# An eight-core decoder layer kernel: the set-up in a new order, lag-angle rows on GpSimd, FiLM rows later, softplus in two halves

### What is the reference?

```python
# 1. selective scan: d_inner 512, 16 states, 128 steps, for every sequence
xz = einsum(x, in_proj_w); xc, z = split(xz)
xs = silu(conv4(xc) + conv_b)
dt, Bm, Cm = split(einsum(xs, x_proj_w), [64, 80])
dt = softplus(einsum(dt, dt_proj_w) + dt_proj_b)
h[t] = exp(dt * A) * h[t - 1] + dt * Bm * xs        # per channel and state
y = (einsum(h, Cm) + D * xs) * silu(z)
x = layernorm(x + einsum(y, out_proj_w))
# 2. top-32 cross-attention to ctx, FiLM, a diagonal state-space convolution, FiLM, an MLP
scores = Q @ K.T / sqrt(32);  attn = mean over 4 heads of softmax(top 32)
c_t = (attn @ V)
scale_in, shift_in = split(c_t @ W_film_in + b_film_in)
K[d, l] = 2 * sum_n Re(dC[n] * exp(dt[d] * (A_re + 1j * A_im) * l))   # data-free: weights alone
y = s4d(FiLM(layernorm(x)), K);  y = FiLM(y);  x = x + y;  x = layernorm(x + mlp(...))
# 3. nine small MLPs per token, the best by a score (argmax) is taken, then layernorms
```

### What was edited?

- The lag angles' 16 rows are made by POOL; DVE takes them up by eights, and rounds them.
- The three DVE operations on each of the two folded FiLM weights move out of the set-up, to scan units 17 and 20 of block 0, and their store and re-load to a later place; their buffers move with them.
- ACT makes the late magnitudes ahead of the convolutions, sines 0 and 1 behind the second copy, and the silu of z (`sj`), the sines of the gains and the exponential of A_log behind the softplus. The softplus's exponential and logarithm (`se`, `sl`) are cut in halves of two channel groups, so DVE can start on the first half.
- DVE does two of the four convolutions, then the gains' first angles, then the other two.
- The gains of the taps are spread over units 0 to 13, the early loads at the last block are ordered anew, and the tail's wait for its constants stands in front of their first users instead of ahead of the whole tail.
- The tables of places for all four blocks, the tail's lists and its PSUM banks are drawn anew (not shown in full).

```diff
@@ -42,9 +42,10 @@
 LEAD = 2
 PAIRS = 3
 SCALED = 3
-GAINS_AT = (0, 1, 2, 3, 4, 5, 6, 7)
+GAINS_AT = (0, 1, 3, 5, 7, 9, 11, 13)
 TAPS_AT = (7, 12, 14)
-EARLY_LOADS_AT = (0, 1, 2, 4)
+FILM_ROWS_AT, FILM_STORE_AT = (17, 20), 7
+EARLY_LOADS_AT = (0, 2, 3, 4)
 AHEAD_A, AHEAD_P = 1, 2
 XIN_AT = 7
 BY_ACT = 3
@@ -111,74 +112,74 @@
 FIRST = dict(
     pe=["xc0", "xc1", "xc2", "xc3", "xp", "bt", "dt0", "dt1", "dt2", "dt3", "z0", "z1", "z2", "z3", "uT0", "uT1",
         "uT2", "uT3"],
-    act=["xc0", "xc1", "xc2", "xc3", "si", "xp", "bt", "dt0", "dt1", "dt2", "dt3", "z0", "z1", "z2", "z3", "sj",
-         "se", "sl", "uT0", "uT1", "uT2", "uT3"],
+    act=["xc0", "xc1", "xc2", "xc3", "si", "xp", "bt", "dt0", "dt1", "dt2", "dt3", "se0", "z0", "se1", "z1", "z2",
+         "sl0", "z3", "sl1", "uT0", "uT1", "sj", "uT2", "uT3"],
     dve=["xc0", "xc1", "xc2", "xc3", "sr0", "sr1", "sr2", "sr3", "sd0", "sd1", "sd2", "sd3"],
     pool=["sp0", "sp1", "sp2", "sp3"],
 )
 
 AT = [
     dict(
...
@@ -461,7 +463,9 @@
     def wait_done(self, eng):
 
         eng.wait_ge(self.powered, 1)
-        eng.wait_ge(self.film_ld, 16 * 7)
+        eng.wait_ge(self.mags, self.NR + self.NG + 1)
+        eng.wait_ge(self.film_sb, 4)
+        eng.wait_ge(self.bias_row, 3)
 
 
 
@@ -492,16 +496,15 @@
 
 
 
-    def film_rows(self, dve):
-        dve.wait_ge(self.film_ld, 16 * 5)
+    def film_rows(self, dve, part):
+        rows, v = ((P, self.fold0), (CT2 + 1, self.fold1))[part]
+        scale, shift, half_x = v[0:rows, 0:D], v[0:rows, D:2 * D], self.half_x
+        dve.wait_ge(self.film_ld, 16 * self.FILM_LOADS)
         dve.wait_ge(self.film_sb, 4)
         dve.wait_ge(self.bias_row, 3)
-        gb, half_x = self.gb, self.half_x
-        for rows, v in ((P, self.fold0), (CT2 + 1, self.fold1)):
-            scale, shift = v[0:rows, 0:D], v[0:rows, D:2 * D]
-            self.link(dve, dve.tensor_tensor(half_x[0:rows], scale, gb[0:rows, D:2 * D], ALU.mult))
-            self.link(dve, dve.tensor_tensor(shift, shift, half_x[0:rows], ALU.add))
-            dve.tensor_tensor(scale, scale, gb[0:rows, 0:D], ALU.mult).then_inc(self.gained, 1)
+        self.link(dve, dve.tensor_tensor(half_x[0:rows], scale, self.gb[1][0:rows], ALU.mult))
+        self.link(dve, dve.tensor_tensor(shift, shift, half_x[0:rows], ALU.add))
+        dve.tensor_tensor(scale, scale, self.gb[0][0:rows], ALU.mult).then_inc(self.gained, 1)
 
     def powers(self, dve):
         dve.wait_ge(self.mags, self.NR)
@@ -537,7 +540,8 @@
         for dst, src in (
             (self.wv, i_["wv"]), (self.wf, i_["wf"]), (self.brow, i_["film_b"]),
             (self.gate, i_["wide"][0:1, NW - 1:NW].to_broadcast([P, 1])),
-            (self.gb, i_["wide"][0:1, 0:2 * D].to_broadcast([P, 2 * D])),
+            (self.gb[0], i_["wide"][0:1, 0:D].to_broadcast([P, D])),
+            (self.gb[1], i_["wide"][0:1, D:2 * D].to_broadcast([P, D])),
         ):
             sp.dma_start(dst, src).then_inc(self.film_ld, 16)
 
@@ -620,18 +624,30 @@
                 (self.gain_re, late, [ph[:, 0:1]] * NG),
                 (self.gain_im, late, [ph[:, 1:2]] * NG))[n]
 
-    def angles(self, dve, n):
+    def lag_rows(self, pool, done):
+        pool.wait_ge(self.dve_step, 1)
+        pool.wait_ge(self.consts, 6)
+        table, steps, phase = self.tables_at(1)
+        for e, step in enumerate(steps):
+            a = pool.tensor_scalar(table[:, e], self.b, float(step), phase[e], ALU.mult, ALU.add)
+            if e % self.TURNED == self.TURNED - 1:
+                a.then_inc(done, 1)
+
+    def angles(self, dve, n, rows_done=None):
 
         table, steps, phase = self.tables_at(n)
-        if n < 2:
+        if n == 0:
             for e, step in enumerate(steps):
                 last = dve.tensor_scalar(table[:, e], self.b, float(step), phase[e], ALU.mult, ALU.add)
             self.link(dve, last)
         else:
-            dve.wait_ge(self.rowed, n - 1)
             dve.wait_ge(self.angled, n)
+            if n > 1:
+                dve.wait_ge(self.rowed, n - 1)
         for at in range(0, len(steps), self.TURNED):
             rows = min(self.TURNED, len(steps) - at)
+            if rows_done:
+                dve.wait_ge(rows_done, 5 + at // self.TURNED + 1)
             self.link(dve, dve.tensor_scalar(self.turns[:, 0:rows], table[:, at:at + rows], self.MAGIC, -self.MAGIC,
                                              ALU.add, ALU.add))
             whole, part = (v.rearrange("p e d -> p (e d)") for v in (self.turns[:, 0:rows], table[:, at:at + rows]))
@@ -1211,16 +1228,19 @@
                     .then_inc(S["vabs"], 1)
                 act.activation(dt[par][:, c], tile_ps(name, it), ACT.Relu, bias=vec[:, V_DTB + c:V_DTB + c + 1])\
                     .then_inc(S["vrelu"], 1)
-            elif name == "se":
-
-                need(act, "vabs", i, C)
-                act.activation(small, small, ACT.Exp, scale=-1.0).then_inc(S["vexp"], 1)
-                need(act, "vexp", i, 1)
+            elif name[:2] == "se":
+
+                half = slice(2 * c, 2 * c + 2)
+                need(act, "vabs", i, 2 * c + 2)
+                act.activation(small[:, half], small[:, half], ACT.Exp, scale=-1.0).then_inc(S["vexp"], 1)
+                need(act, "vexp", i, c + 1)
                 need(act, "bx", i - 2, C * NS)
-                act.activation(uT[par], small, ACT.Copy, scale=-1.0, bias=-1.0).then_inc(S["w1"], 1)
-            elif name == "sl":
-                need(act, "rest", i, C)
-                act.activation(uT[par], uT[par], ACT.Ln, scale=-1.0).then_inc(S["vln"], 1)
+                act.activation(uT[par][:, half], small[:, half], ACT.Copy, scale=-1.0, bias=-1.0)\
+                    .then_inc(S["w1"], 1)
+            elif name[:2] == "sl":
+                half = slice(2 * c, 2 * c + 2)
+                need(act, "rest", i, 2 * c + 2)
+                act.activation(uT[par][:, half], uT[par][:, half], ACT.Ln, scale=-1.0).then_inc(S["vln"], 1)
             elif name == "x1":
                 need(act, "nb1", i, 1)
                 need(act, "res", i, 2)
@@ -1323,12 +1343,12 @@
                        .then_inc(S["tap" if s < 3 else "conv"], 1)
             elif name[:2] == "sr":
 
-                need(dve, "w1", i, 1)
+                need(dve, "w1", i, c // 2 + 1)
                 dve.scalar_tensor_tensor(out=small[:, c], in0=uT[par][:, c], scalar=1.0, in1=small[:, c], op0=ALU.add,
                                          op1=ALU.add).then_inc(S["rest"], 1)
             elif name[:2] == "sd":
 
-                need(dve, "vln", i, 1)
+                need(dve, "vln", i, c // 2 + 1)
                 need(dve, "rest", i, c + 1)
                 dve.tensor_tensor(small[:, c], small[:, c], uT[par][:, c], ALU.add).then_inc(S["vsum"], 1)
                 need(dve, "vsum", i, c + 1)
@@ -1574,18 +1594,18 @@
             def load_early(part):
 
                 if part == 0:
-                    need_all(sp, ("scan", NB - 2, C * NS), ("su_a", NB - 2, C * NS // 2), ("su_p", NB - 2, C * NS // 2),
-                             ("bx", NB - 2, C * NS))
-                    sp.dma_start(sh.w1, i_["w1"]).then_inc(sh.w1e_ld, 16)
-                elif part == 1:
                     need_all(sp, ("in_mm", NB - 1, 8), ("xp_mm", NB - 1, 1), ("dt_mm", NB - 1, C), ("st_xa", 0, 32))
                     sp.dma_start(sh.fo0, wf_d[0:P, 2 * D:MOD]).then_inc(sh.w3_ld, 16)
                     sp.dma_start(sh.fo1, wf_d[P:CTX + 1, 2 * D:MOD]).then_inc(sh.w3_ld, 16)
                     sp.dma_start(sh.ya0, xa_d[0:P, bass.ts(0, T)]).then_inc(S["g_xa"], 16)
                     sp.dma_start(sh.ya1[0:CT2], xa_d[P:CTX, bass.ts(0, T)]).then_inc(S["g_xa"], 16)
-                elif part == 2:
+                elif part == 1:
                     need_all(sp, ("nsum", NB - 2, C * NS), ("st_xin", 0, 16), ("st_x1", 0, 16))
                     sp.dma_start(sh.xt0, xin_d[:, 0:G, :]).then_inc(ld_y[0], 16)
+                elif part == 2:
+                    need_all(sp, ("scan", NB - 2, C * NS), ("su_a", NB - 2, C * NS // 2), ("su_p", NB - 2, C * NS // 2),
+                             ("bx", NB - 2, C * NS))
+                    sp.dma_start(sh.w1, i_["w1"]).then_inc(sh.w1e_ld, 16)
                     sp.dma_start(sh.x1_0, x1_d[:, 0:G, :]).then_inc(ld_x1[0], 16)
                 else:
                     need_all(sp, ("yg", NB - 2, C))
@@ -1600,6 +1620,8 @@
                         for q in range(setup.QS):
                             if v == 2 + (3 * q + TAPS_AT[2]) // 4:
                                 setup.store_taps(sp, q)
+                    if not back and v == FILM_STORE_AT:
+                        setup.store_film(sp)
                     if v == 1 and older:
                         store_rest(sp, i - 2)
                     if v == 1 and i == 1:
@@ -1633,7 +1655,6 @@
             store_bc(0)
             need(sp, "in_mm", 0, 8)
             load_xT(1)
-            setup.store_film(sp)
             setup.wait_done(sp)
```

(73 more changed lines are left out.)

94 lines of the change are left out of this document (36 added, 58 removed), and 72 rows, old and new, of tables (BANKS_AT, act, dve, pe).

### Where does the old version spend its time?

How to read it: one execution, slowest core, us unless ns; L and a number is a source line. 1 busy time by engine, 2 the same in 40 slices (tenths; PEclk the granted TensorE clock), 3 DMA queues, 4 the chain that set the end, 5 groups by cost and what they waited for, 6 DMA issues and landing times. The chain is left out here.

```text
span 975.2 us, 14763 instructions; the slowest of 8 cores (959.3 to 975.2 us)
## 1 busy us (share of the span) xinstructions
PE 842.7 (86%) x4638; PEld 582.5 (60%) x4638; DVE 736.2 (75%) x1803; ACT 642.6 (66%) x1223; POOL 556.3 (57%) x630
## 2 busy tenths in 40 slices
PE   2845998769999679999778889999899999999994
PEld 0313777657856557666666667678554656645763
DVE  7858975798787998759999558899553688365564
ACT  5668779988996977689977838698215554124231
POOL 1004785999675598758679569488535302234332
PEclk9875999889996889999978989999999999999997
DMA  6022133323134114123311833142150000000001
GB/s 200 14 78 65 46 84 80 99 66 109 44 109 106 44 44 119 44 63 108 86 46 44 222 117 89 34 116 65 53 153 0 1 1 1 11 1 12 12 12 43
DMA packets 23353, 64.43 MB, mean 66 GB/s; under 512 B 4391, under 2 KB 5864, under 8 KB 22764
## 3 DMA queue, kind: packets, MB, share of 16 engines
q1 hardware_dynamic: 23276, 63.49, 23.8%
HBM read 54.57 MB, written 8.92 MB: 65 GB/s over the span
## 5 line engine op out<-in xcount | busy, mean ns | idle before, releaser
L1833 POOL TENSOR_TENSOR arena<-arena 128x512 f32<-128x512 f32 x256 | 335.8, 1323 | 92.5 <-DVE arena L1777 77.2
L1777 DVE TENSOR_TENSOR_SCAN arena<-arena,psum 128x512 f32<-128x512 f32 x256 | 301.8, 1205 | 50.4 <-ACT arena L1727 25.0
L1656 PE MATMUL psum<-arena 128*128 128x128 f32 x1024 | 174.7, 298 | 37.4 <-ACT arena L1717 19.2
L1656 PEld LDWEIGHTS psum<-arena 128*128 128x128 f32 x1024 | 130.8, 153 | 93.6 <-issue 48.8
L1727 ACT ACTIVATE arena<-arena 128x508 f32<-128x508 f32 x256 | 176.2, 715 | 3.2 <-DVE arena L1777 3.1
L1717 ACT ACTIVATE arena<-arena 128x256 f32<-128x256 f32 x384 | 166.3, 500 | 15.2 <-PE psum L1656 13.6
L1677 PE MATMUL psum<-arena 128*128 128x128 f32 x1024 | 167.3, 290 | 0.0
L1677 PEld LDWEIGHTS psum<-arena 128*128 128x128 f32 x1024 | 132.7, 152 | 1.6 <-issue 1.6
L1840 POOL TENSOR_TENSOR arena<-arena 128x256 f32<-128x256 f32 x128 | 84.5, 661 | 9.9 <-PE psum L1656 9.9
L2424 POOL TENSOR_SCALAR arena<-arena 128x2 f32<-128x2 f32 x38 | 9.0, 237 | 120.5 <-DVE arena L2298 119.6
L1002 PE MATMUL psum<-arena 128*128 128x512 f32 x64 | 36.4, 705 | 20.1 <-DMA arena<-in_vec_dram 12.0
(11 more groups left out here) (266 smaller groups left out, 1531.1 us busy)
## 6 DMA issues: line engine op xcount, KB each, us to landing
arena<-bc_scratch SPq DMA_DIRECT2D x64, 512.0 KB, 4.6
arena<-in_xT_dram SPq DMA_DIRECT2D x4, 512.0 KB, 5.7
bc_scratch<-arena SPq DMA_DIRECT2D x8, 256.0 KB
arena<-in_x_dram SPq DMA_DIRECT2D x4, 512.0 KB, 6.9
arena<-in_w_dram SPq DMA_DIRECT2D x2, 1024.0 KB, 8.7
out_dram<-arena SPq DMA_DIRECT2D x8, 256.0 KB, 2.0
arena<-in_ctx_dram SPq DMA_DIRECT2D x4, 384.0 KB, 7.3
x_scratch<-arena SPq DMA_DIRECT2D x3, 512.0 KB, 5.9
```

The source lines that it names most:

```text
L1656: mm = pe.transpose(bx_slot(i, u)[:, b * L:(b + 1) * L], su[:, at, b, u % 2], ident)
L1777: dve.tensor_tensor_scan(ring[:, slot(i, u)], decays[:, (i * C * NS + u) % DECAYS], bx_slot(i, u), 0.0, ALU.mult, ALU.add).then_inc(S["sca ...
L1833: pool.tensor_tensor(h, h, Cb[:, rows_of(i, u) % PAIRS, state(u) % 2], ALU.mult).then_inc(S["hc"], 1)
```

### What were the times without the change?

| what | value |
| --- | --- |
| time, median of 3 runs (lowest to highest) | 981.91 us (976.29 to 982.29) |
| the profiled execution's own time | 977.34 us |
| its span on the slowest core (all cores: 959.3 to 975.2) | 975.2 us |
| PE busy | 842.7 us (86%) |
| DVE busy | 736.2 us (75%) |
| ACT busy | 642.6 us (66%) |
| POOL busy | 556.3 us (57%) |
| granted TensorE clock, mean of the slowest core | 0.923 |
| PE busy of 150 us between 100 and 250, 550 and 700 us | 128.83, 139.42 us |
| PE busy of 60 us between 790 and 850 us | 59.60 us |

### Faster or slower?

Faster: a run takes 2.4% less time than it did.

| | before | changed |
| --- | --- | --- |
| time, median | 979.38 us (976.29 to 982.29) | 955.25 us |
| ratio, 95% interval | | 0.9764 (0.9729 to 0.9799) |
| profiled execution: own time; span of the slowest core | 977.34; 975.2 us | 952.37; 950.4 us |
| PE, DVE, ACT, POOL busy | 842.7, 736.2, 642.6, 556.3 us | 833.1, 726.2, 651.2, 565.4 us |

The kernel got 2.4% faster, 24 us by the medians; 972 us were predicted.

What follows compares the result with a forecast made beforehand. Up to 84 us one chain was taken to bound the kernel: DVE's queue, a wait for ACT, DVE again. Terms 7 - 1 + 3 + 1 = 10 us (set-up, FiLM rows, junction, places) gave 972 us, range 963 to 983 us.

Steps and rivals of the forecast that it cites:

- FiLM rows: Set-up, DVE: moving six operations takes 2.6 us off the chain; they return among block 0's scans, counted as 1 us.
- new tables of places and tail lists: Re-drawn places in the four blocks and tail: counted as 1 us gained, with a wide doubt.
- The wait named: Set-up: DVE idles 8.20 us for ACT before the softplus; nearly all of it was to go.
- its three terms: Set-up: 2.6 us of FiLM rows and nearly all of 8.20 us wait gained, about 4 us lost; sum 7 us.
- the later silu of x: Set-up: gains' angles between the convolutions put the silu of x and all behind it later by about 4 us.
- The lag rows: Set-up: no gain from moving them to POOL; 16 at 725 ns are 11.6 us, DVE's roundings still end near 24 us.
- The junction of loop and tail: Between loop and tail: PE's 3.4 us wait for DVE's constants removed and kept, as PE is busy later; 3 us gained.
- The way to the other side: Slower case: extra scan waits, about 5 us in each of four blocks; POOL rows delay set-up by 8 us; 992 us.

### Why was the prediction right in direction and wrong in size?

The prediction was 10 us faster (972 us, at most down to 963); it was 24 us, 955.25 us. Spans below are medians over cores with a mean granted clock of at least 0.92, in which the changed kernel takes 948.8 us and the kernel before 967.0 to 970.1 us, by the chip.

Three parts make the measured gain. On one chip they add up so: the kernel before takes 970.1 us; with the new order of the early loads alone 963.8 us; with all of the change but the places 961.7 us; with the new places as well (and only the FiLM rows still in the set-up) 949.2 us. The main cause is thus the re-drawn places of the four blocks, 12.5 us, together with the moves that they were drawn for. The early loads give 6.3 us. The earlier set-up gives 2.1 us before the places are new, and its main move alone 6.4 us once they are. Two steps of the prediction failed: it priced the places at 1 us, and the early loads at nothing.

- **The re-drawn tables of places of the four blocks, 11.3 us.** With these tables alone as before, the changed kernel's cores took 960.1 us instead of 948.8. The prediction counted "new tables of places and tail lists" as 1 us, "with a wide doubt", without a row behind it: mis-sized by a factor of ten. Its tail half was right, as the old tail lists alone made no difference (947.7 us). What inside the tables does it is partly seen. In block 2 of one core DVE waited 5.5 us less for the scans' two inputs (4.2 and 2.6 us with the old places, 1.3 us with the new). In block 1 DVE's twelve softplus operations took 9.3 us instead of 13.2, as fewer of them ran beside one of POOL. Which moved step is responsible was not isolated, and neither was whether the tables would help the kernel before, without the other parts; there blocks 0 and 2 were as short as in the changed kernel (138.0 and 156.1 us, 138.3 and 156.1 us), so that much of the 11.3 us is loss that the moved work would have caused at the old places.
- **The order of the early loads, 7.8 us.** Put back alone in the changed kernel it made 956.6 us; done alone in the kernel before, it took 6.3 us off. The prediction gave it no term at all. The 1 MB weight stood ahead of inputs that block 3 needs in its first units; the transfer engines were full for 20 us, a 512 KB load took 16.8 us to land instead of 6.2, and DVE stood still for 8.6 us. The span is a rough measure here (3.0 us only, over six cores with a clock of at least 0.93); the ninth scan of block 3 is a firm one: on every core it started 20.6 to 23.9 us after the first in the kernel before, 13.9 us with the new order alone, 21.1 to 25.7 us with the old order in the changed kernel. The waits of the last block in the trace of the kernel before show the 8.6 us. A diff that moves a transfer has to be priced at the place where it goes to.
- **The softplus ahead of z and silu on ACT, 6.4 us** (955.2 us with ACT's old order alone). The wait named, 8.20 us, was the one that went, and the first scan came 9.6 us earlier (79.6 instead of 89.2 us) where 7 us were summed; with ACT's old order alone it came at 90.1 us, and at 86.1 and 88.4 us on the two cores with a clock of 0.93. That 7 us comes near is luck in part. Of its three terms, the 2.6 us of the FiLM rows were not had (0.3 us, below), and the cost of about 4 us for the later silu of x was hardly there: on core 0 the silu came 2.0 us later, the last copy ahead of the softplus 0.8 us.

The three undone one by one make 25.5 us, more than the 18 to 21 us between the two kernels, so they overlap, or the chips' 3 us is in them. That they lean on each other shows from the other end: adding the whole set-up with old places to the new order of the loads brought only 2.1 us (963.8 to 961.7), though its scans began 9.6 us earlier, since in the profiled executions block 0 took 141.0 us instead of 138.8 and the tail 284.3 instead of 280.6. An earlier start was worth little until the places were drawn again for the moved work.

The granted clock rose together with the gain: by the medians of the profiled executions from 0.79 to 0.83 in the set-up and from 0.97 to 0.99 in block 3. Among cores with a mean clock of 0.930 to 0.935 alone the changed kernel takes 950.0 us and the kernel before 959.2 to 963.6 us, by the chip. So 9 to 14 us of the gain stand at an equal clock; whether the clock brings the rest, or only follows the waits that went, was not separated.

The smaller steps:

- The FiLM rows were to take 2.6 us off the chain and cost 1 us among the scans. They did neither: back in the set-up they left the first scan at 79.9 us and the span at 949.2 us. Once the softplus is early, DVE has about 3 us of waits behind its tables in any case, and the rows fit into them. Two savings on one chain were added as if both could be had.
- The lag rows were to gain nothing. Right: put back on DVE, 947.6 us. The reason was half right. The sum took 725 ns for each of 16; they took 12.63 us together, but a row alone took 0.48 us (median, below).
- The junction of loop and tail was to give 3 us. It gave next to nothing: PE's 3.4 us wait for constants was followed by others of 2.0 and 3.2 us, for the tail's start and for a load, and the tail took 279.8 us instead of 280.2. A wait taken away is kept only if nothing else ends right behind it; that PE is full 70 us later does not show that.
- The way to the other side, places that make a scan wait more in every block, pointed at the right lever with the wrong sign. Its time does not come out of its terms either: 20 and 8 us on top of 972 us make 1000 us, and 992 us leaves the 8 us out.

The table loads of ACT bear on the set-up: each took 1.28 us in this trace, which is the Trainium skill's 1283 ns ("ScalarE: Activation LUTs", What ACT_TABLE_LOAD costs). The changed order has more of them ahead of the scans, eight instead of six, and still wins, as most of them now lie where DVE is busy, with its tables or with the sums and powers behind the softplus.

### What carries over to other kernels?

In a kernel whose steps are placed by hand among a steady loop, price a re-drawn table by undoing it alone; here it was worth more than any of the moves that it was drawn for. Ask the waits of every stage that a diff touches, the last block's too, and look at which large load stands in front of a small one that is needed first. And do not add two savings on one chain before asking what ends the wait when the first is gone.

### What did the runs show of the hardware?

POOL's rows and DVE's long operations held each other up, POOL by far the more. The rows of the changed kernel, core 3 (ns min/median/max, first and last start):

```profile
L632 POOL TENSOR_SCALAR arena<-arena x16: 478/479/2405, 11.3 to 23.4; 128x256 f32<-128x256 f32 x16
```

Fourteen of the sixteen took 0.48 to 1.17 us; the two that started beside DVE's rounding of 2048 columns (1.24 us at 16.57) and its subtraction (2.36 us at 17.85) took 1.52 and 2.40 us, about as long as these or a little longer. DVE's two operations on 768 columns beside the first rows took 0.72 and 1.11 us; they take 0.56 and 0.96 us in the kernel before. In the kernel with the lag rows on DVE the four small POOL operations on the identity met the same pair twice:

```profile
L1883 POOL TENSOR_SCALAR arena<-arena x4: 597/1913/3355, 16.3 to 23.5; 128x128 f32<-128x128 f32 x4
```

Their median is 1913 ns, and 678 ns in the kernel before, where they ran beside DVE's short operations of about 0.4 us. The Trainium skill says that a DVE operation in a 2-port mode contends with GpSimd for a shared port pair, which the first to issue holds for the whole instruction, and that one with two inputs in SBUF contends with a GpSimd instruction that reads SBUF ("SBUF — State Buffer", Who interferes with whom); these durations agree with it. So handing rows to POOL while DVE works on the first half of them delayed the second half by about 3 us here (1.52 + 2.40 less two times 0.48).

The same happens to DVE inside the loop. With all places old, the softplus's first sum (128x512, two inputs) took 1.10 to 1.43 us in block 1, each beside one of POOL's products; with the new places the same four operations fell where POOL rested and took 0.67 to 0.68 us.
